# Loads of the last layer's weights and of the dense inputs put in another place of a three-layer interaction network's DMA queue

**Profile.** How to read it: one execution, slowest core, us unless ns; L and a number is a source line. 1 busy time by engine, 2 the same in 40 slices (tenths; PEclk the granted TensorE clock), 3 DMA queues, 4 the chain that set the end, 5 groups by cost and what they waited for, 6 DMA issues and landing times.

```text
span 510.0 us, 5048 instructions
## 1 busy us (share of the span) xinstructions
PE 493.0 (97%) x1601; PEld 295.4 (58%) x1601; DVE 445.6 (87%) x407; ACT 334.1 (66%) x481; POOL 397.5 (78%) x255
## 2 busy tenths in 40 slices
PE   5688899999999999999999999999999999999998
PEld 2377655655556665656565665656565665656762
DVE  2379899999999999999999999999999999989720
ACT  2365859485775859496675859495775859586622
POOL 6478889978898888879798888889798887747350
PEclk9989999999999999999999999999999999999998
DMA  4766683918265472909174552809183552902000
GB/s 140 220 167 166 136 221 89 251 22 230 53 170 121 134 157 61 228 13 253 31 192 99 143 148 88 204 18 243 34 219 72 159 130 69 221 0 84 0 0 0
DMA packets 25499, 63.56 MB, mean 125 GB/s; under 512 B 7105, under 2 KB 12641, under 8 KB 21634
## 3 DMA queue, kind: packets, MB, share of 16 engines
q1 hardware_dynamic: 21378, 62.20, 46.9%
q0 software_dynamic: 4096, 1.06, 2.2%
HBM read 61.66 MB, written 1.57 MB: 124 GB/s over the span
## 4 chain that ended last, share of the span: by engine, by line
PE 85%; DVE 5%; DMA 3%; issue 3%; SPq 2%; ACT 1%; POOL 1%; DVEq 0%; ACTq 0%
PE y L584 40%; PE y L561 11%; PE y L574 11%; PE y L563 11%; PE y L546 9%; DMA x_rows<-gathered 2%; DVE z_plain L413 1%; DVE z_whole L413 1%; PE h1a L661 1%; DVE rest_whole L394 1%; SPq L297 1%; PE h1b L661 1%; DMA rot<-x_rows 1%; PE y L552 1%; POOL gathered L329 1%
## 5 line engine op out<-in xcount | busy, mean ns | idle before, releaser
L347 POOL TENSOR_TENSOR z_low<-z_whole,z_high 128x1024 fp32r<-128x1024 f32 (+1 forms) x103 | 230.3, 2268 | 35.1 <-ACT z_high L676 34.8
L584 PE MATMUL y<-z_plain,w_plain 128*128 128x512 f32 (+1 forms) x544 | 237.4, 569 | 0.9 <-DVE z_plain L413 0.8
L584 PEld LDWEIGHTS y<-z_plain,w_plain 128*128 128x128 f32 x544 | 102.5, 190 | 85.9 <-issue 77.6
L329 POOL DMA_INDIRECT gathered<-table,idx x128 | 122.4, 956 | 34.4 <-issue 32.8
L676 ACT ACTIVATE z_high<-z_whole 128x1024 fp32r<-128x1024 f32 (+1 forms) x103 | 101.8, 1004 | 53.2 <-DVE z_whole L413 51.7
L561 PE MATMUL y<-z_high,w_high 128*128 128x512 f32 (+1 forms) x272 | 126.4, 467 | 3.0 <-ACT z_high L676 3.0
L563 PE MATMUL y<-z_high,w_low 128*128 128x512 f32 (+1 forms) x272 | 102.9, 381 | 0.0
L574 PE MATMUL y<-z_low,w_high 128*128 128x512 f32 (+1 forms) x272 | 88.5, 427 | 0.9 <-POOL z_low L347 0.9
L676 ACT ACTIVATE rest_parts<-rest_whole 32x512 fp32r<-32x512 f32 (+1 forms) x51 | 30.8, 604 | 71.7 <-DVE rest_whole L394 70.9
L561 PEld LDWEIGHTS y<-z_high,w_high 128*128 128x128 f32 x272 | 51.7, 190 | 29.9 <-ACT z_high L676 15.1
L574 PEld LDWEIGHTS y<-z_low,w_high 128*128 128x128 f32 x272 | 49.8, 188 | 24.3 <-issue 13.9
(11 more groups left out here) (82 smaller groups left out, 467.6 us busy)
## 6 DMA issues: line engine op xcount, KB each, us to landing
xrep<-x_rows SPq DMA_DIRECT2D x120, 256.0 KB, 9.2
rot<-x_rows SPq DMA_DIRECT2D x30, 512.0 KB, 6.1
rot<-x_rows SPq DMA_DIRECT2D x19, 256.0 KB, 3.1
gathered<-table,idx POOLq DMA_INDIRECT x128, 4.1
xrep<-x_rows SPq DMA_DIRECT2D x16, 128.0 KB, 3.8
rest_rot<-x_rows SPq DMA_DIRECT2D x15, 128.0 KB, 2.1
w_staging<-w SPq DMA_DIRECT2D x2, 512.0 KB, 5.3
w_plain<-w SPq DMA_DIRECT2D x2, 512.0 KB, 6.7
```

Source lines behind the costliest of these rows:

```text
L329: nc.gpsimd.indirect_dma_start(out=gathered[:, u, q * EMB:(q + 1) * EMB], out_offset=None, in_=table, in_offset=bass.IndirectOffsetOnAxis( ...
L347: nc.gpsimd.tensor_tensor(out=z_low[:, no % SPLIT_RING, :, 0:n], in0=z_whole[:, whole_no[layer, c, k] % WHOLE_RING, :, 0:n], in1=z_high[:, ...
L584: last = nc.tensor.matmul(y_of(layer, c)[:, 0:cols[c]], w_plain[layer][:, j, t, :], z_plain[:, no % PLAIN_RING, t, 0:cols[c]], start=k + t ...
```

**Old kernel.**

- median of 3 runs (lowest to highest): 510.69 us (509.65 to 511.34)
- the profiled execution's own time: 512.79 us
- its span in the profile: 510.0 us
- PE busy: 493.0 us, 97%
- DVE busy: 445.6 us, 87%
- POOL busy: 397.5 us, 78%
- ACT busy: 334.1 us, 66%
- mean granted clock of TensorE: 0.993
- chain that ended last: PE, DVE, DMA: 85%, 5%, 3%

**Reference program.**

```python
x0 = e; h = e                          # e: [512, 32 fields, 16]
for i in range(3):
    z = (x0[:, :, None, :] * h[:, None, :, :]).reshape(B, F * G, E)
    y = relu(einsum('oc,bce->boe', Ws[i], z) + bs[i])     # 128 outputs
    x_keep, h = (y[:, :64], y[:, 64:]) if i != 2 else (y, y)
    xs.append(x_keep)
z = sum(concatenate(xs, axis=1), axis=2)                  # [512, 256]
h = concatenate([z, dense_ctx], axis=1)                   # dense_ctx: [512, 16]
h = maximum(h @ W_top1 + b_top1, 0); h = maximum(h @ W_top2 + b_top2, 0)
out = h @ W_top3
```

**Patch.** The two loads of the last layer's weights (`w2`, 512 KB each) are issued behind the pair rows of chunk 1 and ahead of its replicated rows; before, they followed chunk 0's replicated rows. The six loads of the dense inputs and their weight rows (32 KB each) are issued right behind layer 1's weights; before, they followed chunk 1's replicated rows. ScalarE and VectorE split the dense inputs right after layer 1's weights; before, they did so in chunk 2 and behind chunk 3.

```diff
             sp.dma_start(w_plain[1][:], w1[:, 0:PLAINS]).then_inc(w_loaded[1], 16)
+            sp.wait_ge(dense_cleared, 2)
+            for g in range(3):
+                rows = slice(FIELDS * g, FIELDS * g + EMB)
+                sp.dma_start(dense_sb[rows, :], dense).then_inc(dense_loaded, 16)
+                sp.dma_start(top1d_sb[rows, :], top1[2 * P:2 * P + EMB, :]).then_inc(dense_loaded, 16)
...
             for c in range(chunks):
                 store_x0(c)
                 load_rot(c)
-                load_xrep(c)
-                if c == 0:
+                if c == 1:
                     sp.dma_start(w_whole[2], w2[:, PLAINS:UNITS]).then_inc(w_loaded[2], 16)
                     sp.dma_start(w_plain[2][:], w2[:, 0:PLAINS]).then_inc(w_loaded[2], 16)
-                if c == 1:
-                    sp.wait_ge(dense_cleared, 2)
-                    for g in range(3):
...
+                load_xrep(c)
...
             make_w_low(1)
+            make_dense_low()
             make_rest(0)
...
                 make_layer(2, c)
-                if c == 3:
-                    make_dense_low()
...
             make_w_high(1)
+            make_dense_high()
             act.wait_ge(bias_loaded, 16)
...
-                if c == 2:
-                    make_dense_high()
                 if c == 0:
                     make_w_high(2)
```

More of the change, by code:

```diff
@@ L301, in _ @@
                 load_rot(c)
-                load_xrep(c)
-                if c == 0:
+                if c == 1:
                     sp.dma_start(w_whole[2], w2[:, PLAINS:UNITS]).then_inc(w_loaded[2], 16)
                     sp.dma_start(w_plain[2][:], w2[:, 0:PLAINS]).then_inc(w_loaded[2], 16)
-                if c == 1:
-                    sp.wait_ge(dense_cleared, 2)
-                    for g in range(3):
-                        rows = slice(FIELDS * g, FIELDS * g + EMB)
-                        sp.dma_start(dense_sb[rows, :], dense).then_inc(dense_loaded, 16)
-                        sp.dma_start(top1d_sb[rows, :], top1[2 * P:2 * P + EMB, :]).then_inc(dense_loaded, 16)
+                load_xrep(c)
             sp.dma_start(top1_bias_sb[:], top1_bias).then_inc(top_loaded, 16)
```

**Forecast.** TensorE was taken to bound the kernel from 80 to 480 us and VectorE to pace the fill before it. A +0.3 us later layer 2 and perhaps 0.2 us for dense inputs gave about +0.4 us: 511.0 us, range 508.6 to 513.0.

**Outcome.** The kernel now needs 1.2% more time.

The kernel became slower: 517.16 us (516.17 to 518.60, 4 runs) against 511.01 us (509.65 to 511.95, 4 runs) of the kernel before, measured beside it. The ratio is 1.0125 with a 95% interval of 1.0088 to 1.0162. That is 6.15 us between the medians, where 0.4 us was forecast.

A forecast was written before the change was run, and what follows sets the result against it.

The forecast's parts named there:

- a sum of about 0.4 us more than before: Whole kernel: +0.3 us from VectorE's later layer 2 of chunk 0, perhaps 0.2 us over from the dense loads and splits.
- TensorE bounds from 80 us on, VectorE sets the fill, and the end shifts with VectorE's start of layer 2: TensorE gapless from 80 to 480 us; VectorE's layer 2 of chunk 0 starts near 35.2 instead of 34.9 us: +0.3 us.
- Chunk 1's store lands near 23 us and VectorE's waits in front vanish: Fill: store about 4 to 5 us earlier; waits for replicated and pair rows (2.26 and about 3 us) mostly vanish.
- The weights, issued near 25 us, take 6 to 7 us and land at 31 to 32 us: Last layer's weights in the fill: second half lands at 31 to 32 us, in place of just under 27.6.
- The 3.5 us counted from the landing to the end of the evacuation: ScalarE in the fill: weight split 1.32 us, three roundings about 1.3, layer 1's first evacuation 0.90, done about 35.2 us.
- The dense loads and splits fit into a wait of VectorE, with perhaps 0.2 us over: Early fill: they fit into VectorE's wait of 2.70 us before 14.08 us, costing perhaps 0.2 us.
- ScalarE, in order, holds the evacuation behind the weights: Fill: ScalarE splits the late weights before layer 1's first evacuation, which is done about 35.2 us instead of 32.84.

**Why the prediction was wrong.**

The forecast was 511.0 us, from a sum of about 0.4 us more than before; measured were 517.16 us, or 6.15 us more. The main cause of the measured loss is that the last layer's weights, issued behind chunk 1's store and its pair rows, landed some 9 us later than before (at about 36.3 us instead of 27.3, by issue and time to landing). ScalarE waited 6.60 us for them, the first evacuation of layer 1 stood behind that wait, and VectorE, which sets the pace of the fill, began layer 2 of chunk 0 at 39.77 us instead of 34.85. With the weights moved alone the kernel took 515.61 us against 510.69: some 4.9 of the 6.2 us (3.6 to 6.6 by the interval). The second cause is the dense inputs' loads in front of the first gathers: moved alone, with their splits, 513.07 us, or 2.4 us more. The two overlap: with both, chunk 1's store came later by 1.9 us than with the weights alone (pair rows at 25.09 instead of 23.20 us), and the weights by 1.5 us (ScalarE's split at 36.29 instead of 34.81), not by the full 2.6 us that chunk 0's store had lost.

How much later than in the kernel before VectorE started two of its products, and how much longer the median time was than that of the kernel before measured beside it, in us:

| what was changed | layer 2 of chunk 0 | layer 0 of chunk 3 | median time |
|---|---|---|---|
| the whole change | +4.92 | +6.11 | +6.15 |
| the weights moved alone | +3.43 | +4.60 | +4.92 |
| the same, with nothing issued behind them until they had landed | +1.28 | +2.41 | +2.84 |
| the dense loads and splits moved alone | +2.72 | +2.68 | +2.38 |
| the dense loads moved alone | +2.33 | +2.28 | +2.95 |
| the whole change, ScalarE splitting the weights behind the evacuation | +3.54 | +3.48 | +4.37 |

Point by point:

- *TensorE bounds from 80 us on, VectorE sets the fill, and the end shifts with VectorE's start of layer 2.* Right in kind, short in size. TensorE is without a gap from 90 to 480 us after the change, and the lag at chunk 3 is within 0.9 us of the time lost in every row of the table. But it is not the lag at layer 2 in every row: it grew by 1.1 to 1.2 us in the three runs in which ScalarE's split of the weights held up the evacuation, and not at all in the other three. In the whole change VectorE waited 1.13 us for ScalarE in that stretch instead of 0.74, and a rest product took 4.58 us instead of 3.85. How much of this is ScalarE's order and how much TensorE's lower clock there, no run separates.
- *Chunk 1's store lands near 23 us and VectorE's waits in front vanish.* Right with the weights moved alone: pair rows issued at 23.20 us, and the wait for the replicated rows fell from 2.26 to 0.51 us. The gain was there and was eaten.
- *The weights, issued near 25 us, take 6 to 7 us and land at 31 to 32 us.* This step failed, by about 3 us. Moved alone they were issued at 25.43 and 26.06 us, close to the forecast, but their second half took 8.7 us and came at about 34.8. Less was queued ahead, but chunk 1's replicated rows, 1 MB, were now queued behind, and the sum counted only what lay ahead. When these were held until the weights had landed, the half took 7.2 us, layer 2 started at 36.13 us instead of 38.28, and the kernel took 514.07 us. That is 1.5 of the 8.7 us; why the half still took more than 6 to 7 us stays open. The 3.5 us counted from the landing to the end of the evacuation were right (34.81 to 38.25).
- *The dense loads and splits fit into a wait of VectorE, with perhaps 0.2 us over.* This step, a cost of nothing, failed too: it cost 2.4 us. The splits did fit: with the loads alone moved the kernel took 513.64 us, with loads and splits 513.07, the same within their intervals. But the wait they were to fill was for the gathered rows, and the loads delayed its end: with the loads alone moved, the fourth gather landed 5.20 us after its issue instead of 2.67, and chunk 0's store was issued at 12.54 us instead of 10.01. The sum costed the instructions that fill the wait and not the traffic that ends it.
- *ScalarE, in order, holds the evacuation behind the weights.* Right as a mechanism: with the split put behind the evacuation, the whole change took 515.06 us instead of 517.16, VectorE's start of layer 2 moved from 39.77 to 38.39 us, and its lag at chunk 3 fell from 6.11 to 3.48. So a large part of what the late weights cost was this order; the rest is the late weights themselves and the dense loads.

**What to carry to other kernels.**

An idle stretch that a DMA ends is not free space for other DMAs: what is put into it can move its end, so ask which transfer ends the wait and what will share the engines with it. When a load is moved later in a queue, its new landing can depend on what lies behind it as well as on what lies ahead (here 1.5 of 8.7 us), and everything that stands behind its consumer in program order moves with it; putting that work ahead of the consumer won part of the loss back. In this pipeline's fill the engine that sets the pace carried its lag to the end, and where the engine feeding it was behind as well, the lag first grew by another 1.1 to 1.2 us.

**What the runs showed of the hardware.**

- Loads issued later on the same queue slowed those ahead: 512 KB of weights, issued right behind another 512 KB, took 8.7 us to land with 1 MB issued behind and 7.2 us without. The Trainium skill, DMA: Bandwidth & Descriptors, section Queues, rings and completion order, says that each engine takes a ring's descriptors in order but that a later one may finish its write before an earlier one. No trace here shows single descriptors, so the runs neither bear this out nor contradict it: they show only that the later loads cost the earlier ones time. Which resource they share, no run here shows.
- TensorE's granted clock fell to 0.50, that is 1.2 GHz of 2.4, after gaps: after the change TensorE was busy 1.57 of the 4 us from 34 to 38 us and not at all in the last two of them, the clock stood at 0.50 from 38 to 42 us, and the eight plain matmuls of 128x256 that begin layer 2 took 3.75 us where the kernel before had 1.97. No run isolates what of the loss this is.
- A small product on VectorE lasted as long as GpSimd's subtractions beside it. In the kernel after, by the timeline:

```profile
16.77 0.41 DVE L393 TENSOR_TENSOR rest_whole<-rest_rot 32x256 f32<-32x256 f32 x1 [1.75 <-DMA rest_rot<-x_rows]
...
27.60 3.76 POOL L346 TENSOR_TENSOR z_low<-z_whole,z_high 128x512 fp32r<-128x512 f32 x3 [4.06 <-ACT z_high L674]
...
30.34 1.30 DVE L393 TENSOR_TENSOR rest_whole<-rest_rot 32x256 f32<-32x256 f32 x1
...
52.02 4.58 DVE L393 TENSOR_TENSOR rest_whole<-rest_rot 32x512 f32<-32x512 f32 x1
52.32 3.74 POOL L346 TENSOR_TENSOR z_low<-z_whole,z_high 128x512 fp32r<-128x512 f32 x3
```

The same product takes 0.41 us with GpSimd idle and 1.30 us when it starts inside GpSimd's subtractions, and it ends 0.28 us after them (31.64 and 31.36); that of the next chunk takes 4.58 us and ends 0.54 us after them (56.60 and 56.06). The Trainium skill, SBUF — State Buffer, section SBUF: two separate sides, calls the port pair that VectorE and GpSimd share an exclusive lock: where VectorE's instruction has two inputs in SBUF, as this product has, the one that comes second is blocked, for the whole instruction. The trace agrees that VectorE stands until GpSimd is through; but in the second case it differs: VectorE's record starts 0.30 us ahead of GpSimd's first subtraction, and yet the product ends only behind the third. So the lag of a fill may also depend on what GpSimd happens to be doing when VectorE comes to such a product. No experiment isolated this.
